# Pair-attention stage of a two-layer graph transformer: sums finished on ScalarE and GpSimd, spare products on TensorE

## What was changed

- All five projections `y1` are issued after turn 39, one after the other, in place of three between turns.
- `pair` takes PSUM slots 0 and 1 in turn, `exT` always slot 2, in place of three slots shared by both.
- DVE only forms the reciprocal of the row sums. ACT multiplies by it with four activations of 125x64, and POOL adds the 125x256 half to x.
- The statistics of a tile come two steps later, its normalization one more step after them than before.
- POOL's multiplication by the counts of step g waits until DVE is through with step g+1, its merge included.
- PE gets seven products of 125x512 behind the second `pair`, and one of 125x128 in every step ahead of the value products. Nothing reads their results.

```diff
-NORM_LAG = 3
+SPARE = 7
+STATS_LAG = 2
+NORM_LAG = 4
-PROJECTED = (34, 36, 38, TURNS, TURNS + 1)
+PROJECTED = tuple(range(TURNS, TURNS + NT))
...
-            at = k % (2 if name[0] in BESIDE_EDGES else 3 if name[0] in BESIDE_SUMS else
-                      self.SLOTS)
+            if name[0] == "pair":
+                at = name[2] % 2
+            elif name[0] == "exT":
+                at = 2
+            else:
+                at = k % (2 if name[0] in BESIDE_EDGES else self.SLOTS)
... (gpsimd)
-            for g in range(NT * H + LAG + SUM_LAG):
+            for g in range(NT * H + LAG + SUM_LAG + STATS_LAG):
                 i, h = divmod(g, H)
                 if i < NT:
                     pool.wait_ge(sig("pair_exp"), g + 1)
+                    if (g + 1) // H + 1 < NT:
+                        pool.wait_ge(sig("merged"), H + g + 2)
+                    elif g + 1 < NT * H:
+                        pool.wait_ge(sig("bias_ready"), g + 2)
                     Sg = S[:, g % SCORED, :]
                     pool.tensor_tensor(Sg, Sg, counts[:, i, 0:N].bitcast(F32),
                                        ALU.mult).then_inc(sig("pair_weighted"), 1)
-                if g >= LAG + SUM_LAG and (g - LAG - SUM_LAG) % H == H - 1:
+                j, left = divmod(g - LAG - SUM_LAG - STATS_LAG, H)
+                if 0 <= j < NT and left == H - 1:
                     rsqrt_ln()
+                j, h = divmod(g - LAG - SUM_LAG, H)
+                if 0 <= j < NT and h % 4 == 3:
+                    b = h // 4
+                    pool.wait_ge(sig("sums_used"), 2 * j + b + 1)
+                    half = slice(256 * b, 256 * (b + 1))
+                    pool.tensor_tensor(x[:, j, half], x[:, j, half], otmp[:, half], ALU.add)\
+                        .then_inc(sig("heads_added"), 1)
... (tensor)
+                if g == 1:
+                    for _ in range(SPARE):
+                        mm(sums[0:P, 0:512], ident[0:P, 0:P], hea[:, 0:512], start=True,
+                           stop=True, skip_group_check=True)
...
-                    at = head_at(h)
+                    at, spare = head_at(h), 512 * (h // 4) + HW
+                    mm(sums[0:P, spare:spare + 128], ident[0:P, 0:P], hea[:, 0:128], start=True,
+                       stop=True, skip_group_check=True)
... (scalar)
+                j, h = divmod(g - LAG - SUM_LAG, H)
+                if 0 <= j < NT and h % 4 == 3:
+                    b = h // 4
+                    act.wait_ge(sig("sums_inverted"), 2 * j + b + 1)
+                    if j:
+                        act.wait_ge(sig("heads_added"), 2 * (j - 1) + b + 1)
+                    for n in range(4):
+                        at = 512 * b + WIDE * n
+                        last = act.activation(otmp[:, HD * (4 * b + n):HD * (4 * b + n + 1)],
+                                              ring.psum[3][0:P, at:at + HD], ACT.Copy,
+                                              scale=rden[:, 4 * b + n:4 * b + n + 1])
+                    last.then_inc(sig("sums_used"), 1)
... (vector)
-                    st.did(v.reciprocal(r, r))
-                    st.wait()
-                    TT(o.rearrange("p (h e) -> p h e", h=4), s4[:, :, 0:HD],
-                       r.unsqueeze(2).to_broadcast([P, 4, HD]), ALU.mult)\
-                        .then_inc(sig("sums_used"), 1)
-                    v.wait_ge(sig("sums_used"), 2 * j + b + 1)
-                    st.did(TT(x[:, j, 256 * b:256 * (b + 1)], x[:, j, 256 * b:256 * (b + 1)], o,
-                              ALU.add))
-                    if b:
-                        st.wait()
-                        stats_of_x(j)
+                    v.reciprocal(r, r).then_inc(sig("sums_inverted"), 1)
+                j, left = divmod(g - LAG - SUM_LAG - STATS_LAG, H)
+                if 0 <= j < NT and left == H - 1:
+                    v.wait_ge(sig("heads_added"), 2 * (j + 1))
+                    stats_of_x(j)
```

More of the change, by code:

```diff
@@ L87 @@
 BESIDE_EDGES = ("kT", "qT", "v1", "kn", "ctx", "oT", "y1", "rT")
-BESIDE_SUMS = ("pair", "exT")
 KEYS = (1, 3, 5, 7)
@@ L1287, in _ @@
                     rows_turned(ROWS_TURNED.index(e - 1))
-            for g in range(NT * H + LAG):
-                if g >= LAG:
+            for g in range(NT * H + LAG + SUM_LAG):
+                if LAG <= g < NT * H + LAG:
                     i, h = divmod(g - LAG, H)
@@ L1892, in _ @@
                         .rearrange("p (h e) -> p h e", h=4)
-                    o, r = otmp[:, 256 * b:256 * (b + 1)], rden[:, 4 * b:4 * (b + 1)]
+                    r = rden[:, 4 * b:4 * (b + 1)]
+                    if j:
+                        v.wait_ge(sig("sums_used"), 2 * (j - 1) + b + 1)
                     st.did(TS(r, s4[:, :, HD], 1e-16, None, ALU.add))
                     st.wait()
-                    st.did(v.reciprocal(r, r))
-                    st.wait()
-                    TT(o.rearrange("p (h e) -> p h e", h=4), s4[:, :, 0:HD],
-                       r.unsqueeze(2).to_broadcast([P, 4, HD]), ALU.mult)\
-                        .then_inc(sig("sums_used"), 1)
-                    v.wait_ge(sig("sums_used"), 2 * j + b + 1)
-                    st.did(TT(x[:, j, 256 * b:256 * (b + 1)], x[:, j, 256 * b:256 * (b + 1)], o,
-                              ALU.add))
-                    if b:
-                        st.wait()
-                        stats_of_x(j)
+                    v.reciprocal(r, r).then_inc(sig("sums_inverted"), 1)
[3 more added lines that the diff above has]
+                    stats_of_x(j)
                 j, left = divmod(g - LAG - SUM_LAG - NORM_LAG, H)
```

## The computation

```python
# L1_gnn (GAT): one score for each edge and head, softmax over the edges of a source node
score = s_src + s_dst + (diff * a_dif).sum(-1) + (abs(diff) * a_abs).sum(-1) + (hr_src * hr_dst * a_prd).sum(-1)
alpha = leaky_relu(score, 0.2)
ex = exp(alpha - segment_max(alpha, src)[src])
att = ex / (segment_sum(ex, src)[src] + 1e-16)
out = segment_sum(att[..., None] * h_e[dst], src)          # (625, 8*64)
# L1_mix: linear attention, then its projection
y = attention(xn) @ W_out.T + b_out
x = x + out + y
# L1_ffn
x = x + ffn(layernorm(x))
```

## The kernel as it stood

| | before |
|---|---|
| median of 3 runs, us | 1133.26 (1129.52 to 1134.56) |
| profiled execution, us | 1134.35 |
| its span, us | 1132.5 |
| busy share of the span: PE, DVE, ACT, POOL | 88%, 69%, 29%, 29% |
| mean granted TensorE clock, share of full speed | 0.928 |
| last scatter of the edge stage issued, us from the start | 899.88 |
| first merge of the pair stage on DVE | 913.85 |
| pair stage as the chain has it, to its last exp | 926.21 to 1071.30 |
| last layer's product from there | 1083.05 to 1099.46 |

### Profiler output for the unedited kernel

The page is one execution under the profiler, slowest core; times in us unless marked ns, Lnnn a source line. Parts: engine busy times, 40 slices in busy tenths (PEclk is TensorE's granted clock), DMA queues, the critical chain, the costliest instruction groups (busy, mean ns, idle before and its releaser), DMA issues.

```text
span 1132.5 us, 11946 instructions
## 1 busy us (share of the span) xinstructions
PE 998.9 (88%) x4204; PEld 663.3 (59%) x4204; DVE 779.5 (69%) x1345; ACT 328.7 (29%) x573; POOL 326.3 (29%) x301
## 2 busy tenths in 40 slices
PE   7999977999999989999887969999769739888998
PEld 6974776444484446644453437776556417777874
DVE  8997776443784667744544578998878568999843
ACT  5873543132402222022123112311214203333411
POOL 1008300000200002001000127777777613433400
PEclk9999967999999989999898989999979956788999
DMA  9998200202210213001130334333333294430101
GB/s 300 306 306 256 89 14 1 93 1 110 83 38 1 78 46 108 1 0 54 46 111 1 138 85 130 104 85 99 96 97 90 85 414 181 162 111 28 70 1 46
DMA packets 65314, 115.08 MB, mean 102 GB/s; under 512 B 11393, under 2 KB 43393, under 8 KB 63341
## 3 DMA queue, kind: packets, MB, share of 16 engines
q1 hardware_dynamic: 56301, 93.08, 24.1%
q0 software_dynamic: 8960, 21.31, 6.8%
HBM read 85.88 MB, written 28.49 MB: 101 GB/s over the span
## 4 chain that ended last, share of the span: by engine, by line
PE 45%; DVE 25%; POOL 13%; issue 8%; DMA 7%; ACT 1%; SPq 0%; DVEq 0%; POOLq 0%; ACTq 0%
PE ps L702 17%; PE ps L838 8%; POOL arena L646 6%; DMA pairs<-arena,pairi 5%; PE ps L711 5%; POOL pairs L656 4%; DVE arena L1523 4%; PE ps L694 4%; PE ps L745 3%; DVE arena L1874 3%; DMA arena<-pairs 2%; PE ps L1014 2%; PE ps L888 2%; PE ps L774 2%; PE ps L1039 2%
## 5 line engine op out<-in xcount | busy, mean ns | idle before, releaser
L702 PE MATMUL ps<-arena 128*125 128x512 f32 x400 | 181.0, 608 | 0.0
L589 POOL TENSOR_TENSOR small<-small 125x1 f32<-125x1 f32 x50 | 33.0, 659 | 438.8 <-DVE small L1336 438.8
L702 PEld LDWEIGHTS ps<-arena 128*125 128x125 f32 x400 | 75.8, 194 | 90.2 <-issue 90.2
L702 PE MATMUL ps<-arena,xnT 128*125 128x512 f32 x280 | 123.6, 598 | 5.0 <-DVE x L1787 4.2
L694 PE MATMUL ps<-ident,arena 125*128 125x125 f32 (+3 forms) x545 | 85.6, 299 | 43.2 <-DVE small L1874 14.6
L694 PEld LDWEIGHTS ps<-ident,arena 125*128 125x128 f32 (+3 forms) x545 | 74.9, 178 | 74.8 <-issue 38.7
L921 PE MATMUL ps<-ex_low,high 125*125 125x512 f32 x400 | 107.5, 416 | 0.0
L1194 ACT ACTIVATE arena<-ps,cols 128x125 f32<-128x125 f32 x120 | 43.2, 467 | 215.5 <-PE ps L694 215.5
L656 POOL DMA_INDIRECT pairs<-arena,pairi x80 | 89.6, 1121 | 25.5 <-issue 25.2
L702 PEld LDWEIGHTS ps<-arena,xnT 128*125 128x125 f32 x280 | 52.6, 190 | 69.1 <-issue 67.7
L711 PE MATMUL ps<-arena 66*125 66x313 f32 (+3 forms) x176 | 67.2, 514 | 24.6 <-DVE small L1874 18.3
(11 more groups left out here) (211 smaller groups left out, 1717.5 us busy)
## 6 DMA issues: line engine op xcount, KB each, us to landing
pairs<-fill SPq DMA_DIRECT2D x10, 2500.0 KB, 22.2
arena<-pairs SPq DMA_DIRECT2D x5, 2500.0 KB, 12.5
arena<-pairs SPq DMA_DIRECT2D x10, 1250.0 KB, 5.7
arena<-in_mw SPq DMA_DIRECT2D x6, 2048.0 KB, 8.3
arena<-in_rows SPq DMA_DIRECT2D x16, 250.0 KB
arena<-in_qkv_w SPq DMA_DIRECT2D x1, 3072.0 KB
arena<-in_cw SPq DMA_DIRECT2D x3, 1024.0 KB, 5.1
arena<-in_w_qkvT SPq DMA_DIRECT2D x1, 3072.0 KB
```

What stands on the lines that cost most here:

```text
L702: last = mm(slot[0:m, lo:hi], lhsT_of(k), rhs_of(k)[:, lo:hi], start=(k == 0), stop=(k == ks - 1))
```

## Measured

Run time went down by 1.4%.

| | before | after |
|---|---|---|
| median, us | 1133.38 (4 runs, 1129.52 to 1134.56) | 1116.55 (4 runs, 1115.17 to 1118.38) |
| ratio | | 0.9858 (95% interval 0.983 to 0.9886) |
| profiled execution, us | 1134.35 | 1118.38 |
| its span, us | 1132.5 | 1116.5 |
| mean granted clock | 0.928 | 0.946 |

The kernel is 16.8 us faster. The two profiled executions differ by 16.0 us, and these split by place: 2.9 us up to the landing of the second tile's tables, 13.5 us in the pair stage from there (156.9 to 143.5 us), minus 0.3 us in the last layer.

A forecast was written before the change was run, and what follows sets the result against it. It took TensorE as nearly the limit of the pair stage, ending at about 1060 us against 1076; these 16 us, less 2 for the tail and 3 for a low stretch, left 11 us: 1122 us, range 1110 to 1133.

The forecast's parts named there:

- The edge stage should not move: Edge stage: last scatter still leaves GpSimd at 899.88 us and DVE's first merge stays at 913.85 us; moved projections free only TensorE.
- GpSimd issues descriptors without a gap: Edge stage: GpSimd's gapless descriptor issue sets the last scatter's time, so moving three projections does not change it.
- VectorE sheds about 14 us of work and some 3 us of waits: Pair stage: ten products and additions of 0.967 + 0.424 us leave DVE, about 14 us, plus some 3 us of waits.
- The spare products let TensorE starve less and so hold the clock: Pair stage: a spare product adds 0.3 us per step, so TensorE starves less; low stretches had made up about 40 us.
- feared 1140 us: Slower case, chance 0.08: spare products don't hold the clock, steps of 5.8 us over twice the low stretches, about 1140 us.
- TensorE becomes nearly the limit, 41 steps of 2.9 us: Pair stage from 937 us: TensorE needs 2.9 us of a 3.1 us step, for 41 steps less five scores.
- a step of 3.1 us: Pair stage after the change: the step has 3.1 us, of which TensorE needs 2.9 us.
- The last value product at about 1060 us: End of TensorE's steps in the pair stage: about 1060 us, against 1076 us before.
- 937 + 8 = 945 us: Pair stage: 41 steps counted from 937 us, plus about 8 us for one low-clock stretch at the start.
- A low stretch of the clock stays at the start: Pair stage start: one low stretch of about 8 us stays, since TensorE still idles near 922 to 928 us.
- The 3 us set aside for a later one: Pair stage: 3 us taken from the 16 us gain for a low-clock stretch that remains.
- The tail over ScalarE and GpSimd costs 2 us: End of the pair stage: some 2 us taken from the 16 us gain for the longer tail over ScalarE and GpSimd.

## Afterwards

### Why the prediction was right in its direction, and where its terms were off

**Main cause.** The kernel became faster (1133.38 to 1116.55 us, ratio 0.9858) because VectorE, which paces most of the pair stage, lost work: ten multiplications and ten additions of 125x256, 0.424 and 0.967 us each, eight of each inside the stage. The kernel before with this part alone (ScalarE multiplies, GpSimd adds, statistics later) took 1119.37 us against 1131.35 us, ratio 0.9885. The full change with only this part undone took 1125.94 us, 0.9954 of the kernel before, where the full change had 0.9858. The offload and the later statistics were always moved together, so their shares aren't told apart. The two halves of the gain look different in the traces. Up to its last leaky slope VectorE was busy for 132.5 us and idle for 12.7 us before. With the offload alone it was busy for 125.4 and idle for 10.3; with all but the offload it was busy for 129.3 and idle for 4.0 (in the fastest of ten executions); with the full change it was busy for 123.5 and idle for 6.1. How much of the saved time came by way of TensorE's clock, which fell less often in all of these, stays open.

**The edge stage should not move: held, as far as can be told.** The profile after issued its first table load 3.0 us earlier, which looks like a gain of moving three projections out from between its turns. But with the projections put back the kernel took 1116.09 us, and over eight profiled executions the moment lies between 896.0 and 903.0 us in no firm order. The 3.0 us may be chance; then the true gain is nearer to the 12 to 15 us by which the near relatives of the change beat the kernel before. The reason given, that GpSimd issues descriptors without a gap, is nearly so: before the last scatter it pauses 0.30 to 0.58 us between two instructions, and the profile shows nothing that it waits for.

**VectorE sheds about 14 us of work and some 3 us of waits: right in kind, not in size.** Only eight of the ten pairs lie ahead of its last leaky slope, 11.1 us. Its idle time there fell by 6.6 us. The forecast had no term for collisions. (One of its own prices already held one: the addition of 125x256 took 0.967 us in the stage and 0.42 us at 1073.57 us, where GpSimd was idle.) In the change six merges take 1.33 to 1.34 us in place of 0.80, each beside one of GpSimd's new additions, and three normalizations 1.66 us in place of 0.54, each beside GpSimd's product by the counts: 6.6 us back. With the sums on VectorE the merges are at 0.800 us again. Against this stand 3.1 us less in the small slope of the row minimum, which the forecast hadn't counted either. It meets GpSimd's product about as often, but later in it; that fits the wait by which the product starts behind VectorE's merge (0.257 to 0.293 us in five kernels with it, 0.360 to 0.417 us in three without; the wait by itself was not run).

**The spare products let TensorE starve less and so hold the clock: failed.** The prediction joined this to the offload. Without any spare product the changed kernel took 1118.21 us against 1130.66 us and kept the full clock from 943 us to the end of the stage. The kernel before with a spare product per step took 1129.88 us, 0.997 of the kernel before, and fell to the low clock at three tile ends. (So it wasn't slower either, where the forecast had feared 1140 us should the products not hold the clock.) With the work off VectorE, TensorE has more to do at the tile ends by itself: before, it had 2.03 us of work in 5 there; in the change 3.5 us or more, and 2.97 us without spare products. This isn't the whole of it, for with the offload alone the clock still fell at one tile end, for 13.7 us. With the shared PSUM slots put back the kernel took 1117.45 us, and the clock fell once, for 6.8 us.

**TensorE becomes nearly the limit, 41 steps of 2.9 us: held for the last tile, failed for the rest.** TensorE's own step is 2.91 us, as forecast (0.22 us for the spare product, 0.3 forecast), and from 1034.9 us it leads but for some 4 us around the last scores: its last 11 steps, the last five without scores, took 26.7 us. From 945.1 to 1033 us VectorE leads. Forecast was a step of 3.1 us for it; with sums, statistics, normalizations and collisions 16 of its steps took 56.2 us, 3.51 us each (3.86 before). TensorE's 27 steps in that part took 3.33 us each and not 2.9, some 11.6 us more.

**The last value product at about 1060 us: it ended at 1061.5, and that is luck.** The forecast puts 41 steps behind 937 + 8 = 945 us. TensorE had only 38 left at 945 us (380 records of the value product, ten for each), and the three too many, 8.7 us, nearly pay for the 11.6 us. The kernel before was put at 1076 us, where the trace has 1078.7.

**A low stretch of the clock stays at the start: held.** It lasted from 913 to 944 us in place of 910 to 952. The 3 us set aside for a later one were not needed: there was none.

**The tail over ScalarE and GpSimd costs 2 us: about 1 too much.** From the end of the last value product to the last layer's product it took 5.2 us after and 4.4 before. Measured from VectorE's last leaky slope it is 13.9 against 11.8 us, but there the last turned matrices and value products are in it.

**The sum** came to 11 us where 16.8 were measured, and 16.0 between the two profiled executions. The 3 us set aside for a low stretch that didn't come, some 1 us of the tail and some 1 us of the last value product's shift (17.2 us where 16 were forecast, 2.9 of them from the edge stage, for which no term stood) make up the 5 us to the 16.0.

### What to carry to other kernels

Read for each stretch which engine's own rows follow each other in the chain, and take work off that engine. Count its work over whole tiles: the shortest steps with a merge are the same in both kernels here, 2.8 us, and the gain is in the steps that carry sums and statistics. A low clock of another engine can be a consequence of its stalls. Idle work against it isn't free where that engine leads, and by itself changed 0.3% here, inside the measurement. Work moved to GpSimd isn't free for VectorE: look at every VectorE row that can stand beside it, and place GpSimd's start where VectorE runs something that doesn't slow down (here the row minimum from PSUM, 1.29 us in both kernels). A shift of a few microseconds in a part that other profiles show to vary by 6 isn't a result.

### What the runs showed of the hardware that was not expected

- A VectorE instruction on one element per partition took 0.50 us in place of 0.16, and a 125x512 normalization 1.73 us in place of 0.54, each ending with or shortly behind the GpSimd product beside it. Merges of 125x625 took 1.33 to 1.34 us in place of 0.80 beside a GpSimd addition. The row minimum from PSUM kept its 1.29 us.
- The same GpSimd addition of 125x256 took 1.36 to 1.37 us beside VectorE in the stage and 0.73 us in the idle tail.
- With a spare product per step the low time of the kernel before fell by 21.7 us and its stage didn't get shorter: 157.2 against 156.9 us. VectorE waited as long for TensorE's scores, 9.8 against 10.1 us.
